# Scores of a pair as full-height matmuls against a block-diagonal k, with new step times

**Trace summary.** One profiled execution on the slowest core, in us unless ns is written; L12 is line 12 of the kernel. 1 busy time (PEld: TensorE's weight loads), 2 busy tenths in 40 slices (PEclk: granted clock), 3 DMA queues, 4 the chain that ended last, 5 costly groups with the idle time before them and its releaser, 6 DMA issues.

```text
span 983.4 us, 18255 instructions
## 1 busy us (share of the span) xinstructions
PE 893.3 (91%) x6540; PEld 686.1 (70%) x6540; DVE 508.9 (52%) x1591; ACT 498.1 (51%) x843; POOL 454.1 (46%) x626
## 2 busy tenths in 40 slices
PE   2799999999999999999999999987989989999960
PEld 1567777777777777787877777755768767887750
DVE  2433366444343443435346344425777767788862
ACT  1544465434444344343545433326867756777840
POOL 1201345353443345434345343444457667766671
PEclk9655589555555555555559555558999999999985
DMA  6201121220301213012110100126598766779955
GB/s 199 62 1 64 47 65 54 88 60 24 101 17 43 75 49 103 18 40 77 46 65 23 31 28 17 34 85 231 198 341 298 248 239 234 251 248 334 361 196 175
DMA packets 81761, 119.71 MB, mean 122 GB/s; under 512 B 15643, under 2 KB 38056, under 8 KB 81512
## 3 DMA queue, kind: packets, MB, share of 16 engines
q1 hardware_dynamic: 70280, 94.68, 29.6%
q0 software_dynamic: 9088, 19.68, 5.7%
q10 hardware_dynamic: 2304, 4.20, 1.1%
HBM read 81.56 MB, written 40.86 MB: 124 GB/s over the span
## 4 chain that ended last, share of the span: by engine, by line
PE 83%; ACT 4%; issue 4%; DMA 2%; SPq 2%; POOL 2%; DVE 1%; another core or an unknown queue 1%; POOLq 0%; ACTq 0%; DVEq 0%
PE po L586 11%; PE ps L556 10%; PE pt L573 8%; PE pm L611 4%; PE pm L525 4%; PE pm L595 3%; PE pm L502 3%; PE pm L542 2%; PE pm L533 2%; PE pm L526 2%; ACT P L769 2%; PE pt L484 2%; PE pm L628 2%; PE pm L518 2%; PE pm L657 2%
## 5 line engine op out<-in xcount | busy, mean ns | idle before, releaser
L1260 POOL DMA_INDIRECT xs<-zz,idx x128 | 132.4, 1035 | 294.7 <-PE ps L556 152.7
L1267 POOL DMA_INDIRECT ys<-yo,to x156 | 168.7, 1081 | 79.0 <-issue 44.4
L891 DVE TENSOR_REDUCE mx<-ps 128x8 f32<-128x616 f32 x128 | 101.9, 796 | 151.1 <-PE ps L556 150.9
L769 ACT ACTIVATE P<-pt 77x1024 f32<-77x1024 f32 x128 | 130.4, 1019 | 86.2 <-PE pt L573 82.0
L556 PEld LDWEIGHTS ps<-kc,qc 32*128 32x128 f32 x1024 | 109.1, 293 | 50.7 <-issue 43.8
L1139 DVE TENSOR_TENSOR sl<-sf,sh 128x512 fp32r<-128x512 f32 x156 | 107.0, 690 | 60.1 <-issue 24.5
L556 PE MATMUL ps<-kc,qc 32*128 32x78 f32 x1024 | 127.2, 390 | 1.8 <-DVE mx L891 1.7
L586 PE MATMUL po<-P,v 77*18 77x128 f32 x2048 | 112.3, 397 | 1.3 <-issue 1.1
L586 PEld LDWEIGHTS po<-P,v 77*18 77x18 f32 x2048 | 78.8, 140 | 36.3 <-issue 19.8
L573 PEld LDWEIGHTS pt<-qc,kc 32*77 32x77 f32 x1024 | 71.1, 220 | 40.9 <-issue 28.1
L573 PE MATMUL pt<-qc,kc 32*77 32x128 f32 x1024 | 93.0, 323 | 5.9 <-ACT P L769 4.7
(11 more groups left out here) (209 smaller groups left out, 1847.5 us busy)
## 6 DMA issues: line engine op xcount, KB each, us to landing
ws<-wsd SPq DMA_DIRECT2D x26, 512.0 KB
w1o<-wsd SPq DMA_DIRECT2D x26, 512.0 KB
w2o<-wsd SPq DMA_DIRECT2D x26, 512.0 KB
xb<-xs SPq DMA_DIRECT2D x39, 288.0 KB
wsd<-ws SPq DMA_DIRECT2D x8, 1024.0 KB
y<-ys SPq DMA_DIRECT2D x32, 256.0 KB
xin<-in_x SPq DMA_DIRECT2D x16, 256.0 KB, 4.2
wr<-in_W SPq DMA_DIRECT2D x16, 256.0 KB
```

The source lines that it names most:

```text
L769: eng.activation(P[(2 * p + i) % 4][:, two, :, :], pT[0:CS, :, :].rearrange("m j (g n) -> m j g n", g=4), ACT.Exp, scale=SCALE).then_inc(s ...
L891: eng.tensor_reduce(mx[p % 2][:, :].rearrange("n (j i g) -> n j i g", j=4, i=2)[:, 2 * h:2 * h + 2, i, :], ps[:, :, 0:4 * CE].rearrange("n ...
L1260: eng.indirect_dma_start(out=xs, out_offset=at, in_=zz[b][:, j % 4, :], in_offset=None).then_inc(sems[f"sw{b}"], 16)
L1267: eng.indirect_dma_start(out=ys, out_offset=at, in_=yo[u % NYO][:, q, :], in_offset=None).then_inc(sems[f"ys{u % NYO}"], 16)
```

**Timings so far.**

- Time, median of 3 runs (lowest to highest): 1002.52 us (1002.23 to 1009.84)
- Profiled execution, its own time: 985.22 us
- Span of the profile: 983.4 us
- TensorE busy: 893.3 us (91%)
- VectorE, ScalarE, GpSimd busy: 508.9, 498.1, 454.1 us
- Mean granted clock of TensorE: 0.686
- Score steps (L556), TensorE busy: 127.2 us in 1024 matmuls
- Transposed scores (L573), TensorE busy: 93.0 us in 1024 matmuls
- Chain that ended last, share of TensorE: 83% (L586 11%, L556 10%, L573 8%)

**Computes.**

```python
x = x + xattn(layernorm(x), ctx)      # the stage of the change
x = x + ffn(x)                        # 8 experts, top 2, after it

# xattn, for each sequence b and head h:
q = (ln(x) @ q_w + q_b)               # [128, 16, 8]
k, v = split(ctx @ kv_w + kv_b)       # [77, 16, 8] each
attn = softmax(q @ k.T * 8 ** -0.5)   # [128, 77] per head
out = (attn @ v) @ proj_w + proj_b
```

**Modification.** SC reads k from a new tile, kd, which holds for one pair each head's k in its own 32 partitions and its own 77 columns, and zeros elsewhere. A score step is then two matmuls of 128 x 308 over all 128 partitions, each into a bank of its own, instead of eight of 32 x 78, and it covers all four heads of two groups instead of two heads of all groups. GpSimd clears the two buffers of kd, one at the start and one behind the first XH; the sync queue copies 24 rows of each head's k into its block with four DMAs for a pair (KD). kc loses its 78th column. ST is as before. All times in PAIR and CHUNK are new, and with them the order of the steps.

```diff
--- before.py
+++ after.py
@@ -12,7 +12,6 @@
 
 NB, S, D = 64, 128, 128
 CS, CD = 77, 96
-CE = CS + 1
 H, HD = 16, 8
 E, FF = 8, 512
 BLK = 512
@@ -32,13 +31,14 @@
 ONE_EPS, EPS_EPS = 1.0 + EPS, EPS * EPS
 
 PERIOD = 10.0
-PAIR = dict(SC00=-2.2, SC01=1.1, SC10=2.7, SC11=4.4, MT=7.0, ND=7.1, ST00=9.8, EX00=9.9, ST01=12.2, EX01=12.3, ST10=13.5, EX10=14.0,
-            ST11=15.8, EX11=16.1, PV=18.7, OE=18.7, OT=21.8, ON=24.2, PR=25.9)
-CHUNK = dict(LX=-67.5, A0=-36.8, CT=-36.8, A1=-33.6, A2=-32.5, XH=-32.4, XP=-30.6, XT=-28.4, KP=-21.7, KL=-20.6, QP=-19.6, QL=-18.5,
-             KG0=-14.4, KG1=-11.5, KG2=-11.5, KG3=-11.4, QG0=-11.3, QG1=-11.1, QG2=-7.4, QG3=-4.3, VP=-3.0, B0=37.0, B1=37.1,
-             B2=40.5, B3=40.6, XR=40.6, ZT=46.5, XS=47.7, RT=49.3, LT=51.0, LS=51.1, LE=51.3, TP0=51.7, TP1=52.6, TP2=53.6,
-             TP3=53.7, TP4=53.7, TP5=54.6, TP6=55.2, TP7=55.2, TP8=58.8, TP9=59.1, TP10=60.2, TP11=60.3, TP12=60.3, RK=63.7,
-             TP13=64.0, TP14=64.1, TP15=66.0, TP16=66.1)
+PAIR = dict(KD=-6.694, SC00=-1.342, SC01=0.953, SC10=2.794, SC11=4.894, MT=6.843, ND=7.500, ST00=10.494, EX00=10.544, ST01=12.046,
+            EX01=12.714, ST10=13.726, EX10=13.776, ST11=15.168, EX11=15.954, PV=18.892, OE=19.384, OT=21.259, ON=24.460, PR=26.246)
+CHUNK = dict(LX=-71.094, A0=-37.125, CT=-36.320, A1=-32.605, A2=-32.555, XH=-32.008, XP=-30.446, XT=-28.842, QP=-22.040, KP=-21.275,
+             QL=-20.108, KL=-18.952, KG0=-14.102, QG0=-12.582, QG1=-12.010, KG1=-11.559, KG2=-11.147, KG3=-10.803, QG2=-7.132,
+             QG3=-4.471, VP=3.685, B0=36.892, B1=37.204, B2=40.072, B3=40.122, XR=45.536, XS=47.646, ZT=48.719, RT=50.779,
+             LT=50.829, LS=50.879, LE=50.929, TP0=51.516, TP1=54.578, TP2=54.628, TP3=54.678, TP4=54.728, TP5=54.778, TP6=54.828,
+             TP7=56.287, TP8=58.612, TP9=59.378, TP10=60.094, TP11=61.382, TP12=61.726, RK=64.779, TP13=64.943, TP14=65.280,
+             TP15=66.502, TP16=66.552)
 SCATTER, SCATTER_GAP, LAYER = 66.0, 2.0, 0.8
 
 
@@ -280,7 +280,8 @@
         qh, ql = tile(sa, "qs", [128, TC], R, 2)
         kh, kl = tile(sa, "ks", [128, KC], R, 2)
         qc = tile(sa, "qc", [128, 4, 4, S], R, 2)
-        kc = tile(sa, "kc", [128, 4, 4, CE], R, 2)
+        kc = tile(sa, "kc", [128, 4, 4, CS], R, 2)
+        kd = tile(sa, "kd", [128, 2, 4, 4, CS], R, 2)
         v18 = tile(sa, "v18", [CS, 2, 2, H, 18], F, 2)
         P = tile(sa, "P", [CS, 4, 4, S], F, 4)
         mx = tile(sa, "mx", [128, 32], F, 2)
@@ -378,6 +379,17 @@
                     sel_load(2)
                     sel_load(3)
 
+            def KD(p):
+                c, i, s = p // 2, 2 * (p % 2), p % 2
+                for g in range(4):
+                    w.wait_ge(*kc_done(c, g))
+                w.wait_ge("c_kd", s + 1)
+                if p >= 2:
+                    w.wait_ge("S", 4 * (p - 1))
+                for j in range(4):
+                    load(kd[s][32 * j:32 * j + 24, :, :, j, :].rearrange("p i g m -> p (i g) m").bitcast(F),
+                         kc[c % 2][32 * j:32 * j + 24, i:i + 2, :, :].rearrange("p i g m -> p (i g) m").bitcast(F), f"kd{s}")
+
             def ND(p):
                 c, i = p // 2, 2 * (p % 2)
                 w.wait_ge(*freed("MT", p))
@@ -469,7 +481,7 @@
             load(tokf[0][:, :], tok, "ld_t")
             load(xs[E * AREA:, :].rearrange("(p q) w -> p (q w)", q=4), spare[BLK:, :].rearrange("(p q) w -> p (q w)", q=4), "pads")
             w.wait_ge("ld_t", 16)
-            stages = {"LX": LX, "XT": XT, "ND": ND, "XS": XS, "WL": WL, "WS": WS, "PD": PD, "BX": BX, "BW1": BW1, "BW2": BW2, "RL": RL, "YL": YL}
+            stages = {"LX": LX, "XT": XT, "KD": KD, "ND": ND, "XS": XS, "WL": WL, "WS": WS, "PD": PD, "BX": BX, "BW1": BW1, "BW2": BW2, "RL": RL, "YL": YL}
             for name, *at in order:
                 if name in stages:
                     stages[name](*at)
@@ -547,14 +559,10 @@
                 c, n_ = p // 2, 2 * (p % 2) + i
                 for g in range(4):
                     w.wait_ge(*qc_done(c, g))
-                    w.wait_ge(*kc_done(c, g))
-                w.wait_ge("c_kc", 2)
+                w.wait_ge(f"kd{p % 2}", 64 * (p // 2 + 1))
                 w.wait_ge("mx", 4 * p + 2 * i + h)
-                for g in range(4):
-                    for j in (2 * h, 2 * h + 1):
-                        at_j = slice(32 * j, 32 * j + 32)
-                        ins = eng.matmul(ps[:, j % 2, g * CE:(g + 1) * CE], qc[c % 2][at_j, n_, g, :], kc[c % 2][at_j, n_, g, :],
-                                         start=True, stop=True)
+                for g in (2 * h, 2 * h + 1):
+                    ins = eng.matmul(ps[:, g % 2, 0:KC], qc[c % 2][:, n_, g, :], kd[p % 2][:, i, g, :, :], start=True, stop=True)
                 ins.then_inc(sems["S"], 1)
 
             def MT(p):
@@ -570,7 +578,7 @@
                 for g in range(4):
                     for j in (2 * h, 2 * h + 1):
                         at_j = slice(32 * j, 32 * j + 32)
-                        ins = eng.matmul(pT[0:CS, j % 2, g * S:(g + 1) * S], kc[c % 2][at_j, n_, g, 0:CS], qc[c % 2][at_j, n_, g, :],
+                        ins = eng.matmul(pT[0:CS, j % 2, g * S:(g + 1) * S], kc[c % 2][at_j, n_, g, :], qc[c % 2][at_j, n_, g, :],
                                          start=True, stop=True)
                 ins.then_inc(sems["T"], 1)
 
@@ -752,7 +760,7 @@
                 w.wait_ge("kc", 4 * c + g + 1)
                 if c >= 2:
                     w.wait_ge("T", 8 * (c - 1))
-                eng.activation(kc[c % 2][:, :, g, 0:CS], t[:, 0:KC].rearrange("p (i n) -> p i n", i=4), ACT.Identity,
+                eng.activation(kc[c % 2][:, :, g, :], t[:, 0:KC].rearrange("p (i n) -> p i n", i=4), ACT.Identity,
                                bias=cols[:, 4:5]).then_inc(sems[s], 1)
 
             def MT(p):
@@ -888,9 +896,8 @@
             def SC(p, i, h):
                 w.wait_ge("S", 4 * p + 2 * i + h + 1)
                 w.wait_ge("mT", p - 1)
-                eng.tensor_reduce(mx[p % 2][:, :].rearrange("n (j i g) -> n j i g", j=4, i=2)[:, 2 * h:2 * h + 2, i, :],
-                                  ps[:, :, 0:4 * CE].rearrange("n j (g m) -> n j g m", g=4)[:, :, :, 0:CS], AX.X, ALU.max,
-                                  negate=True).then_inc(sems["mx"], 1)
+                eng.tensor_reduce(mx[p % 2][:, :].rearrange("n (j i g) -> n g i j", j=4, i=2)[:, 2 * h:2 * h + 2, i, :],
+                                  ps[:, :, 0:KC].rearrange("n g (j m) -> n g j m", j=4), AX.X, ALU.max, negate=True).then_inc(sems["mx"], 1)
 
             def XP(c):
                 w.wait_ge("ld_v", N_LDV)
@@ -1194,6 +1201,9 @@
         def _(eng):
             w = Waiter(eng, sems)
 
+            def clear(i):
+                eng.memset(kd[i][:, :, :, :, :].bitcast(F), 0.0).then_inc(sems["c_kd"], 1)
+
             def apply(c, dst, src, shift, factor, name):
                 for i in range(4):
                     eng.tensor_scalar(dst[:, i, :], src[:, i, :], shift[:, i:i + 1], factor[:, i:i + 1], ALU.add,
@@ -1212,6 +1222,8 @@
                 w.wait_ge("xT", c - 1)
                 w.wait_ge("rs0", c + 1)
                 apply(c, xh[c % 2], xin[c % NX], ng[c % 2][:, 0, :], rs[c % 2][:, 0, :], "xh")
+                if c == 0:
+                    clear(1)
 
             def B2(c):
                 b = c % 2
@@ -1266,8 +1278,7 @@
                 at = bass.IndirectOffsetOnAxis(ap=to[u % (NYO + 4)][:, q:q + 1], axis=0)
                 eng.indirect_dma_start(out=ys, out_offset=at, in_=yo[u % NYO][:, q, :], in_offset=None).then_inc(sems[f"ys{u % NYO}"], 16)
 
-            for i in range(2):
-                eng.memset(kc[i][:, :, :, CS:CE].bitcast(F), 0.0).then_inc(sems["c_kc"], 1)
+            clear(0)
             stages = {"A2": A2, "XH": XH, "B2": B2, "B3": B3, "XR": XR, "SW": SW, "SA": SA}
             for name, *at in order:
                 if name in stages:
```

**After the run.** Run time went down by 17.3%.

The changed kernel takes 816.19 us (median of 10 runs, 801.71 to 832.36) beside 1002.38 us (970.55 to 1015.55) for the kernel before; the ratio is 0.827 with a 95% interval of 0.814 to 0.840, taken from the undisturbed runs of each kernel. The profiled run has a span of 798.5 us. The forecast was 950 us with a range of 905 to 988: the side was right, the size far too small.

The account below looks back on a forecast made before the run. The prediction took TensorE at the 1.2 GHz clock to bound attention. 1002.5 us less 55 for score steps gave 947.5, with 3 us gained elsewhere and 3 given back; uncovered waits made it 950, range 905 to 988.

Parts of the forecast that it names:

- TensorE sets the pace in attention: Attention, 300 to 400 us: TensorE busy 99.77 of 100 us at clock 0.50, other engines below half, so TensorE time saved shortens the kernel.
- A step saves 0.18 to 0.78 us at the lower clock, 55 us in all: Score steps: 0.78 us saved between full-height neighbours, 0.18 between row-tiled ones; average 0.55, times some 100 low-clock steps.
- turn to full height: First full-height matmul behind an old row-tiled score step: 0.56 us where the next two take 0.26, so 0.30 more.
- As long as the clock stays there: Attention: condition that TensorE's clock stays at 0.50, the 1.2 GHz level, for saved TensorE time to come off the time.
- this lever: Attention: denser full-height work might keep TensorE's clock up for longer, taking the kernel towards 900 us; no separate chance given.
- a clock that never rises and 1015 us: Some 65 us of attention lose the upper clock, 49 us more; with a late k copy 1015 us; slower overall given 0.06.
- Copies of k and memsets: Copies of k by DMA issued well ahead of their scores; two GpSimd memsets in the start, giving back 3 us.

**Why the prediction named the right side and the wrong size.**

The main cause of the 816.2 us: TensorE's clock. In attention the kernel before ran mostly at the lower level, 1.2 GHz, while TensorE was busy all the time; with the change the upper level, 2.4 GHz, is granted most of the time, both for the new form of the scores and for the new order of the steps. Counted in stretches of 1 us, 544 of 640 us were at the lower level before, and 89 of 460 after. A score step with all that belongs to it takes 5.0 us at the lower level and 3.1 at the upper one, in the kernel before itself. By these two paces, as an estimate, the clock accounts for all but 12 to 16 of the 182 us by which the stretch of the scores is shorter (600 to 418 us).

- **"TensorE sets the pace in attention."** Right: 99.77 of 100 us busy at a clock of 0.50.
- **"A step saves 0.18 to 0.78 us at the lower clock, 55 us in all."** The size of the new step was right: at the lower level it takes 0.51 us between full-height neighbours and 0.81 behind row-tiled ones, which use 32 of the 128 partitions (forecast 0.52 and 0.82), and no turn to full height is paid behind it. The failure lies in the factor, some 100 steps at the lower clock: after the change 25 of 128 steps start there. And at the upper level the saving hardly counts. There the changed kernel takes 3.16 us a step over the whole of attention, beside 2.94 for the old form in its 23 steps, and with every score matmul of the changed kernel done twice the kernel took 801.1 us, no more than the 816.2 without it.
- **"As long as the clock stays there."** This is the step that failed: it took the clock as given. It was written as a side condition, and the sum was made on it; but the clock is a quantity that the change moves. The evidence lay in the two rows that the prediction itself quoted: 56 score matmuls in 20 us at one level and 32 at the other. With 544 us at the lower level, the lever is (an estimate) 544 x (1 - 3.1 / 5.0) = 207 us, against 55 for the work. The prediction named this lever and stopped it at 900 us, a figure that no row supported.
- **The other way round, a clock that never rises and 1015 us.** That did not come. In every execution with the new form the mean clock was 0.85 or more, against 0.65 to 0.69 in those of the kernel before whose clock is on record.
- **The new step times.** The prediction passed over them. With the old form of the scores they took the kernel to 855.7 us (ratio 0.852), though not one matmul differs; what the rows show is full-height steps standing in a row where the clock rises. The prediction had no term for this. Moving only the q projection behind the attention projection and the value projection took it to 966.0 us (ratio 0.967). On top of the new form they bring nothing: the new form with the old times took 794.1 us (ratio 0.786), less than the change as a whole (0.827).
- **Copies of k and memsets.** Small, as forecast: TensorE idled 3.3 us in one place for a copy of k, in the whole kernel, and the first score step starts at 36.3 us instead of 35.8.

How firmly is the cause known? That the clock made the difference is shown by the counts and by the doubled scores. That neither TensorE's busy time nor the amount of work decides the clock is shown by the new order alone, with the same matmuls, which lifted the mean clock to 0.80 to 0.82, and by a pair of runs on the kernel before. 256 matmuls at full height, over all 128 partitions, added to it lifted its clock from 0.65 to 0.68 up to 0.74 to 0.79 and left the time at 985.4 beside 1011.7 us; the same number of columns added as row-tiled matmuls left the clock at 0.65 to 0.66 and cost 11%. So the form of a matmul matters. Whether it is the height is argued, not shown: the full-height matmuls of that pair are also wider (312 columns against 78) and fewer (two a step against eight), and no run changed one of these without the others. I had expected the first of the two runs to fall to 860 to 940 us, so the added work alone is not as strong as the replacement; there the row-tiled matmuls were still in place.

The Trainium skill, in "TensorE: Matmul & The Clock Gate", section "What's actually happening", says that by default the clock is throttled and that activity releases it, judged by how busy the engine has been. This case's trace agrees that there are two levels, that rises follow work, and that idle time goes with falls (nine of the changed kernel's thirteen in attention). It does not agree if busy is read as the busy time of a profile: that was 99.8% at a clock of 0.50. Here the measurement decides.

Two things stay open. One is which of the new order's moves beside the q projection lift the clock. The other is why form and order together are slower than the form alone. In the changed kernel's trace the matmuls of TensorE stand idle for 23 us in sum just before the q projection at its new place, 15.5 us of it put down to "issue", which is time in which the engine waited for nothing that the profile shows; with the old times they are not idle there. Of thirteen falls of its clock in attention, nine come within 1.5 us of the start of such a q projection, each with 2.0 to 3.0 us of idle time before it, as here, in its chain of waits:

```profile
122.97 2.95 issue
125.92 1.47 PE pm L514 x2
```

The clock fell at 126.6 us. The changed kernel with its score matmuls done twice has the same order and fits: there TensorE idles 2 us in sum before the q projection, and only 36 us of the stretch of the scores are at the lower level, against 92. What held that step is not named by the profile, and no run was made on it; that it costs the difference is argued, not shown. Nor can the traces of the two kernels settle it, since the profiled execution with the old times took 816.2 us, longer than that of the changed kernel (800.3).

**What to carry to other kernels.**

Before summing saved matmul time, read the granted clock beside TensorE's busy share. Where TensorE is fully busy at the lower level and the same code shows a faster pace in its stretches at the upper one, multiply the time at the lower level by what the faster pace saves of a step (here 1 - 3.1 / 5.0): that product was the largest term here, 207 us against 55, and a forecast's range has to reach towards it. Then ask of each edit, an edit of order too, whether it makes wide full-height work denser. Replacing small row-tiled matmuls by wide ones padded with zeros can pay even where it saves no matmul time: here the padded ones done twice still gave 801.1 us.

**What was not expected of the hardware.**

TensorE stayed at a clock of 0.50 for 347 us on end (169 to 516 us of the kernel before) while it was busy nearly without a gap (99.77 of 100 us from 300 to 400 us). What it did there was much row-tiled work of 32 rows and many matmuls with weights 18 columns wide, with full-height work scattered between; from 100 to 600 us the two largest groups of matmuls were these (busy us, mean ns):

```profile
L556 PE MATMUL ps<-kc,qc 32*128 32x78 f32 x816 | 101.0, 389 | 0.1
L586 PE MATMUL po<-P,v 77*18 77x128 f32 x1660 | 87.7, 392 | 1.1 <-issue 1.1
```

The same instructions in another order had a mean clock of 0.81 instead of 0.69, and moving a single step changed the time by 3.3%.

Doing more work gave the highest clock: the changed kernel with its scores doubled had 0.92 to 0.94, the changed kernel itself 0.86 to 0.90.
